# Projections in native fp32 as row pairs, in place of two-part fp32r products

## The edit

The projections take the float32 data as it is: no split of x, xn, x2 or of the weights. Two experts of up are a couple, one on rows 0 to 63 and one on rows 64 to 127, into the two banks; so are q and k of the retention. The window's q and k lie on rows 0 to 63, and its v on rows 64 to 127. The retention's value projection and the router use rows 0 to 63, one product after the other. The expert 7 goes from ScalarE and GpSimd to VectorE (10 experts there, 6 on ScalarE and GpSimd). The tables of steps, the PSUM banks and the waits on them are set anew, and the input x has two buffers. Core of the diff:

```diff
-PE_AT = dict(qk=192, v=227, scores=266, ...
+PE_AT = dict(qkv=29, scores=90, ...
-SLOTS_MORE = 6
+SLOTS_MORE = 5
-RELU = (1, 3, 5, 7, 9, 11, 13)
+RELU = (1, 3, 5, 9, 11, 13)
...
-                out = bank[BANK["qk"]]
-                for s in range(2):
-                    last = mm(out[:, 0:BT], qk_w[s][:].rearrange("p a b -> p (a b)"), x_split[:], start=(s == 0), stop=(s == 1))
-                last.then_inc(qk_done, 1)
+                mm(bank[BANK["qk"]][:, 0:BT], qk_w[0:64].rearrange("p a b -> p (a b)"), x_in[n % 2][0:64, :],
+                   start=True, stop=True).then_inc(qk_done, 1)
...
                 for t in range(4):
-                    last = mm(out[0:CT, t * 128:(t + 1) * 128], x_split[:, t * CT:(t + 1) * CT],
-                              v_w[:].rearrange("p s n -> p (s n)"), start=True, stop=True)
+                    last = mm(bank[BANK["v"]][0:CT, t * EMB:(t + 1) * EMB], x_in[n % 2][64:128, t * CT:(t + 1) * CT],
+                              v_w[64:128, :], start=True, stop=True)
                 last.then_inc(v_done, 1)
...
                 for k, out in ((0, bank[BANK["rq"]]), (1, bank[BANK["rk"]])):
-                    for s in range(2):
-                        last = mm(out[:, 0:width(n)], r_w[s][:, 2 * k:2 * k + 2].rearrange("p a b -> p (a b)"),
-                                  xn_split[:, 0:width(n)], start=(s == 0), stop=(s == 1))
+                    rows = slice(64 * k, 64 * k + 64)
+                    last = mm(out[:, 0:width(n)], r_w[rows, 2 * k:2 * k + 2].rearrange("p a b -> p (a b)"),
+                              xn_t[rows, 0:width(n)], start=True, stop=True)
                 last.then_inc(rqk_done, 1)
...
                 for c in range(chunks(n)):
-                    last = mm(out[0:CT, c * 128:(c + 1) * 128], xn_split[:, c * CT:(c + 1) * CT],
-                              rv_w[:].rearrange("p s n -> p (s n)"), start=True, stop=True)
+                    last = mm(bank[BANK["rv"]][0:CT, c * EMB:(c + 1) * EMB], xn_t[0:64, c * CT:(c + 1) * CT], r_w[0:64, 4],
+                              start=True, stop=True)
                 last.then_inc(rv_done, 1)
...
                 for c in range(chunks(n)):
-                    last = mm(out[0:CT, c * 2 * EXPERTS:(c + 1) * 2 * EXPERTS], x2_split[n % 2][:, c * CT:(c + 1) * CT],
-                              gate_w[:].rearrange("p s e -> p (s e)"), start=True, stop=True)
+                    last = mm(bank[BANK["gate"]][0:CT, c * EXPERTS:(c + 1) * EXPERTS], x2_t[n % 2][0:64, c * CT:(c + 1) * CT],
+                              gate_w[0:64, :], start=True, stop=True)
                 last.then_inc(gl_done, 1)
...
-            def e_up(n, e):
-                if e == 0:
-                    pe.wait_ge(x2_split_ready, n + 1)
-                if e >= 2:
-                    pe.wait_ge(*taken(n, e - 2))
-                elif n:
-                    pe.wait_ge(*taken(n - 1, e - 2 + EXPERTS))
-                for s in range(2):
-                    last = mm(up_ps[e % 2][:, 0:width(n)], up_w[s][:, e], x2_split[n % 2][:, 0:width(n)], start=(s == 0), stop=(s == 1))
-                last.then_inc(up_done, 1)
+            def e_up(n, j):
+                if j == 0:
+                    pe.wait_ge(x2_t_ready, n + 1)
+                for half in range(2):
+                    if j:
+                        pe.wait_ge(*taken(n, 2 * j - 2 + half))
+                    elif n:
+                        pe.wait_ge(*taken(n - 1, EXPERTS - 2 + half))
+                for half in range(2):
+                    rows = slice(64 * half, 64 * half + 64)
+                    mm(up_ps[half][:, 0:width(n)], up_w[rows, j], x2_t[n % 2][rows, 0:width(n)],
+                       start=True, stop=True).then_inc(up_done, 1)
...
-            def w_split(n):
-                pool.wait_ge(x_high, n)
-                TT(x_split[0:64, :], x_in[0:64, :], x_split[0:64, :].bitcast(F32), ALU.subtract).then_inc(x_ready, 1)
...
-            def w_add_v(n):
...
-            def r_low_xn(n):
...
-            def r_add_v(n):
...
-            def r_low_x2(n):
...
```

More of the change, by code:

```diff
@@ L40 @@
 STEPS = 128
[L41 to L47, removed]
@@ L54 @@
-BANK = dict(qk=2, v=4, scores=1, probs=0, values=0, out=3, xn=0, rq=0, rk=3, rv=1, state=3, ret_a=2, x2=4,
-            gate=3, turned=0, fold=3, rscores_a=2, rscores_b=1, ret_b=0)
-SLOTS_MORE = 6
-RELU = (1, 3, 5, 7, 9, 11, 13)
+PE_AT = dict(qkv=29, scores=90, probs=152, values=(185, 196), out=207, xn=246, rqk=257, rv=260, rscores=294,
+             state=342, near=355, far=362, x2=399, gate=418, turned=465, open=537, up=(524, 538, 555, 575, 588,
+             601, 616, 627), down=(567, 582, 587, 619, 623, 629, 631, 636), fold=660)
@@ new lines @@
+ACT_AT = dict(k=10, q=36, v=15, exp=93, probs=113, values=172, out=181, norm1=212, xn=222, move_k=244, kt=305,
+              rv=234, norm2=355, x2=364, exp_gate=407, gates=442, relu=(491, 501, 528, 562, 571, 594),
+              total=617, norm3=666)
+DVE_AT = dict(softmax=49, normalise=64, stats1=156, rotate=194, mask=273, state=297, residual=307, stats2=308,
+              top=332, ids=388, inverse=392, gated=(453, 459, 511, 521, 522, 538, 541, 562, 565, 566),
+              added=582, stats3=585)
@@ new lines @@
+POOL_AT = dict(shift=2, normalise=17, root1=123, rotate=146, root2=265, base=360, diff=301, denominator=303,
+               gates=329, gated=(410, 430, 436, 494, 509, 520), root3=539, finish=612)
+SP_AT = dict(x=0, k=31, v_out=54, v=102, gates_out=433, gates=(447, 469, 539, 516), store=681)
+BANK = dict(qk=1, v=2, scores=2, probs=4, values=0, out=2, xn=4, rq=3, rk=2, rv=4, state=4, ret_a=3, x2=1,
+            gate=0, turned=1, fold=0, rscores_a=4, rscores_b=3, ret_b=0)
+SLOTS_MORE = 5
+RELU = (1, 3, 5, 9, 11, 13)
@@ L68 @@
                   ("w_gate", 128, (EXPERTS,)), ("b_gate", CT, (EXPERTS,)), ("expert_ids", CT, (EXPERTS,))),
-    "experts": (("w_up", 128, (EXPERTS, FF)), ("b_up", FF, (EXPERTS,)), ("w_down", FF, (EXPERTS, EMB)),
+    "experts": (("w_up", 128, (COUPLES, FF)), ("b_up", FF, (EXPERTS,)), ("w_down", FF, (EXPERTS, EMB)),
                 ("b_down", 2 * EXPERTS, (EMB,)), ("gamma", CT, (EMB,)), ("beta", CT, (EMB,))),
@@ L119, in build_tower @@
                     f"p ({' '.join(letters)}) -> p {' '.join(letters)}", **dict(zip(letters, dims)))
[L120 to L124, removed]
+        qk_w = views["w_qk"]
+        v_w = views["w_v"]
         qk_bias = views["b_qk"]
@@ L130, in build_tower @@
         ident = views["ident"]
-        r_raw = views["w_ret"]
-        r_w = [sb(f"r_w{s}", [128, 4, EMB], F32R) for s in "hl"]
-        rv_w = sb("rv_w", [128, 2, EMB], F32R)
+        r_w = views["w_ret"]
         rotary = [sb(f"rotary{i}", [128, 2, BT]) for i in range(BLOCKS)]
@@ L137, in build_tower @@
         causal = views["causal"]
-        gate_raw = views["w_gate"]
-        gate_w = sb("gate_w", [128, 2, EXPERTS], F32R)
+        gate_w = views["w_gate"]
         gate_bias = views["b_gate"]
         expert_ids = views["expert_ids"]
-        up_raw = views["w_up"]
-        up_w = [sb(f"up_w{s}", [128, EXPERTS, FF], F32R) for s in "hl"]
+        up_w = views["w_up"]
         up_bias = views["b_up"]
@@ L157, in build_tower @@
         eps_t = sb("eps_t", [CT, CHUNKS])
-        x_in = sb("x_in", [128, BT])
-        x_split = sb("x_split", [128, BT], F32R)
+        x_in = [sb(f"x_in{i}", [128, BT]) for i in range(2)]
         k_sb = sb("k_sb", [128, HALF])
@@ L184, in build_tower @@
                                 ("rstd", [CT, CHUNKS]), ("shift", [CT, CHUNKS])))
-        xn_split = sb("xn_split", [128, BT], F32R)
+        xn_t = sb("xn_t", [128, BT])
         rot_cos = sb("rot_cos", [128, BT])
@@ L210, in build_tower @@
         gates = sb("gates", [CT, CHUNKS, 5, EXPERTS])
-        x2_split = [sb(f"x2_split{i}", [128, BT], F32R) for i in range(2)]
+        x2_t = [sb(f"x2_t{i}", [128, BT]) for i in range(2)]
         gates_split = sb("gates_split", [128, BT], F32R)
@@ L234, in build_tower @@
         b2_done = sem("b2_done")
-        x_loaded = sem("x_loaded")
-        x_high = sem("x_high")
-        x_ready = sem("x_ready")
+        x_loaded = [sem(f"x_loaded{i}") for i in range(2)]
         qk_done = sem("qk_done")
@@ L264, in build_tower @@
         xn_turned = sem("xn_turned")
-        xn_high = sem("xn_high")
-        xn_split_ready = sem("xn_split_ready")
+        xn_t_ready = sem("xn_t_ready")
         rqk_done = sem("rqk_done")
         rv_done = sem("rv_done")
-        v2_high = sem("v2_high")
         v2_ready = sem("v2_ready")
@@ L284, in build_tower @@
         x2_turned = sem("x2_turned")
-        x2_high = sem("x2_high")
-        x2_split_ready = sem("x2_split_ready")
+        x2_t_ready = sem("x2_t_ready")
         gl_done = sem("gl_done")
-        chain_top = sem("chain_top")
+        logits_ready = sem("logits_ready")
         chain_ids = sem("chain_ids")
@@ L368, in build_tower @@
```

(169 more changed lines are left out.)

53 lines of the change are left out of this document (3 added, 50 removed).

## The computation

```python
qkv = xt @ w1.T + b1                      # window attention, 64 -> 192
...
X = _layernorm(h)
Q = _rope(X @ W_Q); K = _rope(X @ W_K)    # retention, 64 -> 64
V = X @ W_V
...
x = _layernorm(h)
gate_logits = x @ gate_w + gate_b         # router, 64 -> 16
topk_vals, topk_idx = jax.lax.top_k(gate_logits, 2)
h = relu(einsum('bsh,ehf->bsef', x, w1) + b1)      # up, 16 experts, 64 -> 128
expert_out = einsum('bsef,efh->bseh', h, w2) + b2  # down, 128 -> 64
```

## Where the time went without the edit

| | |
|---|---|
| time, median of 3 runs | 786.04 us (785.93 to 796.1) |
| the profiled execution, its own time | 793.38 us |
| its span in the profile | 791.6 us |
| TensorE busy | 747.7 us, 94% |
| GpSimd busy | 596.1 us, 75% |
| ScalarE busy | 512.7 us, 65% |
| VectorE busy | 499.1 us, 63% |
| share of the chain that ended last | TensorE 89%, GpSimd 3%, issue 3% |
| up, share of that chain | 25% |
| down, share of that chain | 23% |

### Profiler output for the unedited kernel

The page is one execution under the profiler, slowest core; times in us unless marked ns, Lnnn a source line. Parts: engine busy times, 40 slices in busy tenths (PEclk is TensorE's granted clock), DMA queues, the critical chain, the costliest instruction groups (busy, mean ns, idle before and its releaser), DMA issues.

```text
span 791.6 us, 20903 instructions
## 1 busy us (share of the span) xinstructions
PE 747.7 (94%) x6836; PEld 536.3 (68%) x6836; DVE 499.1 (63%) x1487; ACT 512.7 (65%) x1168; POOL 596.1 (75%) x973
## 2 busy tenths in 40 slices
PE   2668999999999999999999999999999999999995
PEld 1558877776777777776776767776777767766542
DVE  3255576676666676676766776676766766676542
ACT  2345577667777677666777677776777677765542
POOL 4234587888778887788878887788878887787774
PEclk9995799999999999999999999999999999999998
DMA  2514475675556645565546644665546645465550
GB/s 74 140 33 100 120 240 168 217 224 143 194 144 203 216 131 164 174 209 174 173 130 204 203 139 159 184 204 165 181 129 210 208 130 178 152 199 194 192 195 13
DMA packets 153131, 130.82 MB, mean 165 GB/s; under 512 B 126656, under 2 KB 137408, under 8 KB 152896
## 3 DMA queue, kind: packets, MB, share of 16 engines
q1 hardware_dynamic: 153024, 129.49, 52.8%
HBM read 118.97 MB, written 7.26 MB: 159 GB/s over the span
## 4 chain that ended last, share of the span: by engine, by line
PE 89%; POOL 3%; issue 3%; DVE 1%; SPq 1%; ACT 1%; DMA 1%; POOLq 0%; DVEq 0%; ACTq 0%
PE up L750 25%; PE down L757 23%; PE bank L544 6%; PE bank L508 4%; PE bank L557 3%; PE bank L565 3%; PE bank L672 3%; PE bank L598 3%; PE bank L772 3%; PE bank L634 2%; PE bank L683 2%; PE down L740 2%; PE bank L485 2%; PE bank L522 1%; PE bank L495 1%
## 5 line engine op out<-in xcount | busy, mean ns | idle before, releaser
L1255 DVE SCALAR_TENSOR_TENSOR hidden<-up,up_bias_neg,gate_rows 128x448 f32<-128x448 f32 (+1 forms) x261 | 174.2, 668 | 150.6 <-PE up L750 141.5
L1402 POOL TENSOR_TENSOR hidden<-hidden,gate_rows 128x448 f32<-128x448 f32 (+1 forms) x203 | 225.4, 1118 | 51.7 <-ACT hidden L968 49.8
L757 PE MATMUL down<-hidden,packed_experts 128*64 128x448 f32 (+1 forms) x928 | 201.8, 546 | 0.0
L750 PE MATMUL up<-x_split,up_wh 128*128 128x448 f32 (+1 forms) x464 | 189.4, 408 | 1.4 <-DVE hidden L1255 1.1
L968 ACT ACTIVATE hidden<-up,packed_experts 128x448 f32<-128x448 f32 (+1 forms) x203 | 126.0, 621 | 87.1 <-PE up L750 83.6
L750 PE MATMUL up<-x_split,up_wl 128*128 128x448 f32 (+1 forms) x464 | 169.9, 366 | 0.0
L750 PEld LDWEIGHTS up<-x_split,up_wh 128*128 128x128 f32 x464 | 89.2, 192 | 68.3 <-issue 58.1
L757 PEld LDWEIGHTS down<-hidden,packed_experts 128*64 128x64 f32 x928 | 54.0, 137 | 59.1 <-issue 45.8
L1356 POOL TENSOR_TENSOR rstd<-var_eps,half_power 112x4 f32<-112x4 f32 (+1 forms) x87 | 87.1, 1001 | 6.8
L750 PEld LDWEIGHTS up<-x_split,up_wl 128*128 128x128 f32 x464 | 89.5, 193 | 3.5
L887 ACT ACTIVATE x<-h,shift,rstd 112x128 f32<-112x128 f32 x113 | 46.7, 483 | 18.1 <-POOL shift L1357 18.1
(11 more groups left out here) (150 smaller groups left out, 1526.9 us busy)
## 6 DMA issues: line engine op xcount, KB each, us to landing
gate_rows<-gates_hbm SPq DMA_DIRECT2D x112, 896.0 KB, 6.1
x_in<-in_x SPq DMA_DIRECT2D x56, 112.0 KB, 2.7
k_heads<-k_sb SPq DMA_DIRECT2D x224, 14.0 KB, 2.3
v_heads<-v_hbm SPq DMA_DIRECT2D x224, 14.0 KB, 4.4
v_hbm<-v_tok SPq DMA_DIRECT2D x28, 112.0 KB, 2.4
rotary<-in_rotary SPq DMA_DIRECT2D x7, 448.0 KB, 4.0
out_y<-h SPq DMA_DIRECT2D x28, 112.0 KB, 2.0
packed_experts<-in_experts SPq DMA_DIRECT2D x1, 1640.0 KB, 8.4
```

Source lines behind the costliest of these rows:

```text
L750: last = mm(up_ps[e % 2][:, 0:width(n)], up_w[s][:, e], x2_split[n % 2][:, 0:width(n)], start=(s == 0), stop=(s == 1))
L757: last = mm(down_ps[64 * half:64 * half + 64, 0:width(n)], down_w[:, e], hidden[:, (EXPERTS * n + e) % HIDDEN_BUFS, 0:width(n)], start=Fal ...
L1255: dve.scalar_tensor_tensor(hidden[:, (EXPERTS * n + e) % HIDDEN_BUFS, 0:w], up_ps[e % 2][:, 0:w], up_bias_neg[:, e:e + 1], gate_rows[:, e, ...
L1402: TT(middle, middle, gate_rows[:, e, 0:w], ALU.mult).then_inc(gated_pool, 1)
```

## Forecast, written ahead of the run

The prediction took TensorE to bound every steady slot. Losses of 0.72 us less gains of 0.36 and 0.12 left 0.24 us a slot, 7 us over 28 slots: 793 us, range 768 to 820.

## Timing with the edit

Change in run time: +2.7%.

The changed kernel takes 809.82 us (median of 4 runs, 806.21 to 814.45) against 786.55 us (median of 4, 785.93 to 796.1); the ratio of the means is 1.0268, 95% interval 1.0214 to 1.0323. The prediction said 793 us and a range of 768 to 820: the time lies in the range and the direction is right, but the loss is about 23 us by the medians and not 7.

A forecast was written before the change was run, and what follows sets the result against it.

The forecast's parts named there:

- TensorE bounds every steady slot, and the other engines' relief brings nothing: Steady slots: TensorE busy all 25.30 us, GpSimd 20.70, ScalarE 18.02, VectorE 17.20; splitting work leaving those three is off the path.
- Value projection 0.48 us more, router half of that, 0.24: Retention's value projection: four products in 0.52 us become eight native in 1.00; router loses at most as much, half taken.
- Eight up couples and the couple of q and k gain 0.04 us each, 0.36 us: Up and retention's q and k: native couple 0.86 us with the fill, against 0.80 plus about 0.1 for two experts' fp32r products.
- the slower outcome that it named: Shape change (0.1 us) on both sides of each of eight couples, v not hiding: 0.7 to 0.9 us more a slot, 815 us; slower by over 2%: 0.34.
- The window's v hides beside q and k, 0.12 gained: Window's projections: q and k double from 0.40 to 0.80 us but hide v, worth about 0.52; 0.12 us gained a slot.
- The sum: Per slot: 0.72 us lost at value projection and router, less gains of 0.36 and 0.12, leaves 0.24 lost; 28 slots, 7 us.
- The start: Start of the kernel: it loses its splitting of weights, called small, with no size given.

## Review

### Why the prediction was right in its direction and too small

**The cause.** The retention's value projection and the router each went from four fp32r records to eight native fp32 records a block. One after the other, such records with 112 weight columns start about 0.10 us apart on TensorE here, whether they move 16, 64 or 128 columns, so 0.4 us is added at each, 0.8 us a slot. TensorE is busy for the whole of a steady slot, and the slot went from 25.30 to 26.07 us. With half of these products left out of the changed kernel, which is four records each again, the slot took 25.28 us and the kernel 788.03 us; with this one part brought into the kernel before, its slot took 26.08 us and the kernel 815.74 us, the router going from 0.31 to 0.70 us in the chain and the value projection from 0.35 to 0.74. The Trainium skill (TensorE: Matmul & The Clock Gate, section LDWEIGHTS) says that a weight load's time goes by the columns of the weights and not by its rows, as columns divided by 1.2 in ns; for the 112 columns here that is an estimate of 93 ns. The spacing of the records agrees: in the kernel before with this part brought in, the router's eight records with 112 weight columns took 0.72 us from start to the next product's start on 128 rows (414.20 to 414.92), 0.09 each. The record of one such load is longer, 182 ns there and 176 ns on the 64 rows of the changed kernel, and loads overlap products; that the load is what sets the spacing was not tried by itself.

**TensorE bounds every steady slot, and the other engines' relief brings nothing.** Right. GpSimd, ScalarE and VectorE lost 59.5, 34.5 and 36.4 us of work and the kernel got slower.

**Value projection 0.48 us more, router half of that, 0.24.** The first was near (0.39 in the kernel before with this part brought in, 0.40 by what half of the products took with them). The second was mis-sized: it also took 0.39 to 0.40, because the 16 columns that the router moves save nothing. Halving its term was the mistake; the reason given for it, that it would be at most as much, was no reason for half. In the chain of the changed kernel the two stages show 0.30 and 0.29 more, for router and value projection, as the last record of each runs beside the next piece.

**Eight up couples and the couple of q and k gain 0.04 us each, 0.36 us.** Wrong in sign as the chain counts it. Summed over the pieces of one slot, up went from 7.30 to 7.47 us, and the retention's q and k from 0.81 to 0.95. Most up couples follow a product of another shape (not 64 rows) and take 0.95 us in the chain; one takes 0.86 right after the near scores, which use 64 rows too. The prediction had priced a couple at 0.86 from two down couples in a row, which change no shape between them, and had left the change of shape to the slower outcome that it named. The Trainium skill (TensorEngine Tiling (Array Packing), section Key Properties) says that going to another tiling mode drains the engine; the trace agrees, with about 0.1 us. The same shows where the new order put other pieces between shapes: the product that updates the retention's state went from 0.23 to 0.38 us, the transposes behind both norms from 0.93 to 1.07 together.

**The window's v hides beside q and k, 0.12 gained.** Right: q, k and v went from 0.41 + 0.44 to 0.06 + 0.39 + 0.10 + 0.20 = 0.75 us in the chain, 0.10 gained. The far part (the retention's product with the carried state), which no term had, gained 0.19 (0.54 to 0.35) beside an up couple of its own shape.

**The sum.** With the two stages back at four records each the slot is as before (25.28 against 25.30): gains and losses of all the rest cancel, where the prediction had counted 0.48 us of gain. That, and 0.16 for the router, less 0.08 for the value projection, is where 0.24 us a slot became 0.77, to within 0.03. The way to a slower end that the prediction had named, a change of shape at every up couple and a v that does not hide, is not how it came: v hid, and up with q and k of the retention took 0.31 us more, which gains elsewhere made up for. An end within 2% of the kernel before had seemed likelier (0.48) than one slower by over 2% (0.34). Up should not be blamed by its size: with up alone put back to fp32r the changed kernel took 832.47 us, and its slot 26.55.

**The start.** It was called small. The third of the bias products that open the down sums, one a slot, comes at 123.54 us before and at 115.45 after: the start is 8.1 us shorter in these two profiles. The 22 slots behind it lose 16.9 us and the rest of the run 4.0, together the 12.8 us by which the spans differ (791.6 and 804.4 us). The start's gain goes with TensorE's clock: it was at half (0.50 granted, 1.2 of 2.4 GHz) from about 59 to 89 us before and from about 52 to 69 after. The 25 us stretches from 50 to 100 us show 0.67 and 0.71 before, 0.66 and 1.00 after; an estimate from them is 25 x (0.33 + 0.29 - 0.34) = 7 us at full clock, if TensorE was busy throughout. From 40 to 50 us, ahead of the fall, TensorE was busy for 5.0 of 10 us before and for 9.5 of 10 after. The mean granted clock differs from run to run of one kernel (0.974 to 0.987 in the changed one), so this is no part of the change's worth that could be relied on. What made the clock fall there was not tried.

### What to carry to other kernels

When TensorE is the bound, count its records, not its columns: for small products with 112 weight columns, one after the other, a record took 0.10 us whether it moved 16, 64 or 128, and a format that makes two records of one about doubled that stage (0.31 to 0.70 us, 0.35 to 0.74). A two-part fp32r split, side by side in the moving columns, had kept one record a chunk.
Large products (448 columns) cost about the same either way (up 7.30 us a slot as fp32r, 7.47 as native couples), so there the neighbours decide: keep products of one array shape next to each other.
Before a change of format is valued by its largest part, price the small, one-by-one stages that go with it.

### What the runs showed of the hardware

Two native fp32 products on the two halves of the rows, into two banks, run side by side: a couple of 448 columns takes 0.86 to 0.95 us in the chain, by its neighbours, where four fp32r products over 128 rows take 0.82 to 1.02. A change of array shape costs about 0.1 us by the up couple (0.86 or 0.95), and the product behind the change shows it: with up back on 128 rows a transpose behind it fell from 0.54 to 0.39 us, and the window's q, the first of the 64-row products behind it, rose from 0.06 to 0.24. The mean granted clock differs between executions of one kernel: those of the kernel before lie between 0.972 at 795.33 us and 0.989 at 785.89 us.
